# Attention items of a slot layer: GpSimd forms the variance from the even and odd halves of the bn statistics

**Profiler page.** One profiled execution on the slowest core, in us unless ns is written; L12 is line 12 of the kernel. 1 busy time (PEld: TensorE's weight loads), 2 busy tenths in 40 slices (PEclk: granted clock), 3 DMA queues, 4 the chain that ended last, 5 costly groups with the idle time before them and its releaser, 6 DMA issues.

```text
span 1160.1 us, 33506 instructions
## 1 busy us (share of the span) xinstructions
PE 956.2 (82%) x10789; PEld 754.2 (65%) x10789; DVE 774.4 (67%) x3165; ACT 566.4 (49%) x1787; POOL 504.9 (44%) x1033
## 2 busy tenths in 40 slices
PE   2899999999999997677817667567569999999998
PEld 1777777777777775424605445454458888888887
DVE  7755555565555544887799989899945555555555
ACT  2444444444444434256568888788652222222222
POOL 3198777777775315022385665847940000000000
PEclk9955555555555555698968878878659999999999
DMA  5000000000000010204000000000000000000000
GB/s 190 1 1 0 0 0 0 0 0 0 0 0 0 0 55 1 73 1 181 2 1 2 1 1 2 1 2 1 1 1 2 9 9 9 9 0 9 9 9 9
DMA packets 3880, 17.17 MB, mean 15 GB/s; under 512 B 1008, under 2 KB 1136, under 8 KB 3056
## 3 DMA queue, kind: packets, MB, share of 16 engines
q1 hardware_dynamic: 3824, 16.52, 3.7%
HBM read 14.42 MB, written 2.10 MB: 14 GB/s over the span
## 4 chain that ended last, share of the span: by engine, by line
PE 30%; DVE 16%; POOL 7%; issue 3%; ACT 3%; ACTq 0%; DVEq 0%; POOLq 0%; PEldq 0%
PE bank L1208 15%; PE bank L1201 10%; DVE bn L453 3%; DVE R L739 2%; POOL rs L466 2%; POOL rs L517 1%; DVE mv L457 1%; DVE ring L727 1%; POOL ring L526 1%; DVE ring L612 1%; DVE R L746 1%; POOL nm L464 1%; POOL ve L465 1%; DVE attn_top L716 1%; PE bank L1062 1%
## 5 line engine op out<-in xcount | busy, mean ns | idle before, releaser
L984 ACT ACTIVATE ring<-bank 128x512 f32<-128x512 f32 x128 | 76.5, 598 | 217.0 <-PE bank L1208 210.5
L1208 PE MATMUL bank<-zT_high_,weights_halves 128*128 x512 | 165.6, 405 | 6.5 <-DVEq L320 3.3
L803 DVE TENSOR_TENSOR ring<-ring,bank 128x512 f32<-128x512 f32 x128 | 88.1, 688 | 68.3 <-PE bank L1208 47.5
L1712 PEld LDWEIGHTS bank<-awb,W1B 128*128 128x128 f16 x4096 | 119.0, 104 | 22.2 <-issue 21.5
L1712 PE MATMUL bank<-awb,W1B 128*128 128x4 f16 x4096 | 129.6, 167 | 0.4 <-DVE awb L1543 0.4
L1201 PEld LDWEIGHTS bank<-W1B,ring 128*128 128x128 f32 x1024 | 123.1, 192 | 4.6
L1201 PE MATMUL bank<-W1B,ring 128*128 128x128 f32 x1024 | 123.4, 275 | 0.0
L791 DVE SCALAR_TENSOR_TENSOR X<-bank,R,X 128x128 f32 x256 | 72.1, 345 | 65.0 <-PE bank L1201 65.0
L1208 PEld LDWEIGHTS bank<-zT_high_,weights_halves 128*128 128x128 f32 x512 | 93.1, 191 | 24.0 <-issue 7.2
L1208 PE MATMUL bank<-zT_low,weights_halves 128*128 x256 | 101.0, 394 | 0.0
L1635 ACT ACTIVATE h<-bank,b_h 128x32 f32<-128x32 f32 x128 | 36.7, 287 | 111.3 <-PE bank L1730 111.3
(11 more groups left out here) (395 smaller groups left out, 2307.2 us busy)
## 6 DMA issues: line engine op xcount, KB each, us to landing
X<-x_dram SPq DMA_DIRECT2D x4, 512.0 KB, 5.7
R<-ctxT_dram SPq DMA_DIRECT2D x1, 2048.0 KB, 12.5
R<-ctx_tok_dram SPq DMA_DIRECT2D x1, 2048.0 KB, 7.7
R<-condb_dram SPq DMA_DIRECT2D x1, 2048.0 KB, 7.9
W1B<-wgu_dram SPq DMA_DIRECT2D x1, 2048.0 KB, 13.2
out_dram<-X SPq DMA_DIRECT2D x8, 256.0 KB, 2.0
W1B<-wgf_dram SPq DMA_DIRECT2D x1, 1024.0 KB, 4.6
W1B<-wdn_dram SPq DMA_DIRECT2D x1, 1024.0 KB, 15.2
```

The source lines that it names most:

```text
L803: tt(ring[2 + f][e % 2][:], ring[f][e % 2][:], bank[2 + f][:], ALU.mult).then_inc(S("prod"), 1)
L984: act.activation(ring[f][e % 2][:], bank[f][:], ACT.Silu).then_inc(S("ffn_silu"), 1)
L1208: last = mm(ps, wgu2[w_][:, e, at:at + P], zT2[z_][:, ds(n * 512, 512)], start=(i == 0), stop=(i == 2))
L1712: last = mm(psC[g][:, 4 * p:4 * p + 4], EWp[i][:, g * (BG // 2) + p, :], awb[g][:, 2 * p:2 * p + 2, :].rearrange("p b k -> p (b k)"), star ...
```

**Starting point.**

| what | value |
|---|---|
| time, median of 3 runs | 1162.68 us (1162.34 to 1164.6) |
| the profiled execution's own time, and its span | 1161.85 us, 1160.1 us |
| busy over the span: PE, VectorE, ScalarE, GpSimd | 82%, 67%, 49%, 44% |
| 700 to 720 us: busy VectorE, ScalarE, GpSimd, PE of 20 us | 18.59, 17.16, 10.08, 13.37 |
| 660 to 680 us: busy VectorE, ScalarE, GpSimd, PE of 20 us | 18.49, 15.24, 18.32, 12.58 |
| bn_aggr instructions at L457 between 571.5 and 844.6 us | 352, median 150 ns |

**Reference program.**

```python
def _ln(x, g, b):
    mu = jnp.mean(x, axis=-1, keepdims=True)
    var = jnp.mean(jnp.square(x - mu), axis=-1, keepdims=True)
    return (x - mu) * jax.lax.rsqrt(var + LN_EPS) * g + b
scale = D ** (-0.5)                       # D = 128
...
slots = q_mu + jnp.exp(q_logsig) * noise
for _ in range(T):                        # T = 3
    prev = slots
    q = _ln(slots, lnq_g, lnq_b) @ wq + bq
    logits = jnp.einsum('bnd,bkd->bnk', k, q) / scale
    attn = jax.nn.softmax(logits, axis=-1) + EPS_ATTN
    attn = attn / jnp.sum(attn, axis=1, keepdims=True)
    upd = jnp.einsum('bnk,bnd->bkd', attn, v)
    slots = upd @ wu + bu + prev
    h = _ln(slots, lnm_g, lnm_b) @ w1 + b1
    slots = jax.nn.gelu(h, approximate=False) @ w2 + b2 + slots
    slots = _ln(slots + x_cls[:, None, :], lnp_g, lnp_b)
```

**Modification.** For A items VectorE no longer runs bn_aggr, nor waits between bn_stats and it; GpSimd reads the six statistics and computes four times the variance plus EPS from the two halves: the squared difference of the means, plus 4/C times the sum of the two squared deviations, plus four times EPS. The root so found is half of what it was, and the logits' SCALE is doubled where they are used. Since GpSimd now reads the statistics buffer, VectorE waits for GpSimd's root of two items earlier ahead of bn_stats.

```diff
--- before.py
+++ after.py
@@ -513,7 +513,15 @@
                 done(pool, "z_stats", k)
                 if KINDS[k] in "NF":
                     own.do(pool.tensor_scalar(nm[0][u][:], mv[0][u][:, :, 0], -1.0, None, ALU.mult))
-                own(pool.tensor_scalar(ve[0][u][:], mv[0][u][:, :, 1], EPS, None, ALU.add))
+                if KINDS[k] == "A":
+                    mean_e, square_e, mean_o, square_o = (bn6[0][u][:, :, i] for i in (1, 2, 4, 5))
+                    own.do(pool.tensor_tensor(nm[0][u][:], mean_e, mean_o, ALU.subtract))
+                    own(pool.tensor_tensor(ve[0][u][:], square_e, square_o, ALU.add))
+                    own.do(pool.tensor_tensor(nm[0][u][:], nm[0][u][:], nm[0][u][:], ALU.mult))
+                    own(pool.tensor_scalar(ve[0][u][:], ve[0][u][:], 4.0 / C, 4.0 * EPS, ALU.mult, ALU.add))
+                    own(pool.tensor_tensor(ve[0][u][:], ve[0][u][:], nm[0][u][:], ALU.add))
+                else:
+                    own(pool.tensor_scalar(ve[0][u][:], mv[0][u][:, :, 1], EPS, None, ALU.add))
                 root = pool.tensor_tensor(rs[0][u][:], ve[0][u][:], mhalf[:], ALU.pow)
                 if KINDS[k] in "NF":
                     own(root)
@@ -680,7 +688,15 @@
                 elif kind == "F":
                     done(dve, "p_turned", k - NG)
                     own(tt(group(X, n), group(X, n), group(slots, n), ALU.add))
-                ln_stats(dve, own, "z", 0, nth(k, "NAMF"), n, u, slots if kind in "AM" else X)
+                m = nth(k, "NAMF")
+                if m >= 2 and [c for c in KINDS if c in "NAMF"][m - 2] == "A":
+                    after(dve, "z_rstd", m - 2)
+                if kind != "A":
+                    return ln_stats(dve, own, "z", 0, nth(k, "NAMF"), n, u, slots if kind == "M" else X)
+                after(dve, "z_rstd", nth(k, "NAMF") - 2)
+                for q in range(TPG):
+                    last = dve.bn_stats(bn6[0][u][:, q], one(slots, n * TPG + q))
+                last.then_inc(S("z_stats"), 1)
 
             def keep_v(k, n, u):
                 done(dve, "kv", k)
@@ -716,7 +732,7 @@
                 own(dve.tensor_reduce(ta4[u][:], bank[4 + u][:, 0:TPG * NS].rearrange("p (q s) -> p q s", s=NS),
                                       AX_X, ALU.max))
 
-                own(stt(ta4[u][:], ta4[u][:], SCALE, group(kb, n), ALU.mult, ALU.add))
+                own(stt(ta4[u][:], ta4[u][:], 2 * SCALE, group(kb, n), ALU.mult, ALU.add))
                 tt(mx[u][:], group(kb, n), ta4[u][:], ALU.subtract).then_inc(S("attn_max"), 1)
 
             def attn(k, n, u):
@@ -946,7 +962,7 @@
                 for q in range(TPG):
                     cs = slice(q * NS, (q + 1) * NS)
                     last = act.activation(ring[4][u][:, cs], bank[4 + u][:, cs], ACT.Exp, bias=mx[u][:, q:q + 1],
-                                          scale=SCALE, accum_out=sm[u][:, q:q + 1])
+                                          scale=2 * SCALE, accum_out=sm[u][:, q:q + 1])
                 last.then_inc(S("attn_exp"), 1)
 
             def gelu(k, n, u):
```

**Predicted.** The prediction took VectorE and GpSimd to set the item pipeline's pace by turns: 6.3 us saved on VectorE against 10.4 us lost on GpSimd at two turns, about 4 us slower, 1166.5 us, range 1160 to 1173 us.

**Outcome.** The edit cost 0.78% of the run time.

| | median | runs |
|---|---|---|
| before, measured beside it | 1163.14 us | 1162.34 to 1164.6 us |
| after | 1173.86 us | 1171.93 to 1175.35 us |

The ratio is 1.0078, with a 95% interval of 1.0059 to 1.0096: 0.8% slower, 9 us by the ratio. The forecast was 1166.5 us, 4 us slower, with 1160 to 1173 us as the range: the direction held, the forecast loss was less than half of the measured one, and the median lies just above the range. (The two medians of the table are 10.7 us apart; the ratio, applied to the 1162.68 us on which the forecast was built, gives 1171.7 us.) The profiled execution of after took 1171.93 us.

The account below looks back on a forecast made before the run.

Parts of the forecast that it names:

- Where the loss lies: Item pipeline, two turns from M to A: closing roots of the last four M items share steps with the first four A items.
- GpSimd's room elsewhere: Steps with little M work: GpSimd is busy 10.08 of 20 us, so it has room for the added operations.
- How large it is: GpSimd at the turns: 1.3 us more per A item, four steps at each of two turns, 10.4 us lost.
- The saving on VectorE: Where VectorE leads: about 0.45 us less per A item, eight in the first iteration, about three in each other, 6.3 us.
- The strongest other side: At the turns queues absorb half the added work; VectorE's saving counts in nearly all 24 items: 1157 us; chance of faster 0.18.

**Why the prediction was wrong in size.**

The main cause: at each of the two turns from M items (hidden layer) to A items (attention) GpSimd sets the pace, and the new operations lengthen its step from 4.93 to 6.30 us. With the change at those eight items alone the kernel lost 0.72% (interval 0.54 to 0.91%), with it at the sixteen others the time was 0.05% less than before (interval 0.20% less to 0.09% more). The whole change lost 0.78%.

- **Where the loss lies: right but for the first run of A items.** The prediction placed it at the two turns, where the roots of the last M items' closing normalization share GpSimd's steps with the first A items, and said that GpSimd's room elsewhere would absorb it. The two runs just named bear out both halves, as far as the times can tell. In the traces the room did not quite suffice in the first A run: GpSimd's roots follow each other there at 2.25 us, VectorE waits 3.5 us in all for the roots that the change makes it wait for, and from the first A item's statistics to the first M item's it takes 20.17 us, against 19.25 us before. The prediction put no loss there.
- **How large it is: right within a fifth.** It said four steps of 1.3 us at each turn, 5.2 us, and 10.4 us in all. By the ends of the closing roots, three steps grew by 1.4 us (4.89 to 6.31, 4.93 to 6.30, 4.93 to 6.31) and the fourth by 0.3 (4.29 to 4.61): it has no addition of the conditioning any more, so GpSimd had some room in it. That is 4.5 us at the first turn; over an iteration with the second turn the trace shows 77.25 against 73.13 us, 4.1 us. The two make 8.6 us, close to the 9 us by the ratio. That 1.3 us came so near is in part luck: it was put together from mean lengths of 270 to 320 ns, which no new operation at the turn has. They take 0.20 us, or 0.56 and 0.65 us beside VectorE's large operations.
- **The saving on VectorE: wrong, and this made the sum wrong.** The prediction took the four aggregations in each 4.31 us step, seen where VectorE leads, for those of A items, and counted 14 times 0.45 us, 6.3 us. They are M items' aggregations. By the lags (how many steps after an item's first stage each further stage of it runs), the logits' maxima and updates in that stretch belong to A items that began five to seven steps earlier; the items whose statistics are taken in the same steps are already the next kind. The A items of an iteration take theirs at the turn, where GpSimd leads (the last bn_stats of the second A run ends at 696.3 us, VectorE leads from 697.9 us on), and in the first run while the pipeline fills, where the chain of waits of the kernel before goes through the aggregations of five of the eight A items. After the change that stretch has the same four aggregations and the same 4.31 us.
- **What the saving was worth: 1.3 to 2.0 us instead of 6.3.** With the aggregations taken away and one operation on GpSimd as before, the ratio was 0.9988 (0.9973 to 1.0003), which can't be told from no change. With GpSimd's new work and the aggregations left in, it was 1.0076, the whole loss. The traces resolve more: from the first A item's statistics to the last F item's it took 241.48 us before and 239.52 us with the aggregations taken away; with GpSimd's new work, 252.13 us with the aggregations and 250.83 us without. Of the 2.0 us, 1.3 lie in the first A run. There VectorE, with the aggregations gone, finished its statistics sooner and then waited 1.18 and 0.46 us for TensorE's first two groups of logits, where it had waited 0.94 us and not at all before the change.
- **The strongest other side fell.** It had the saving count in nearly all 24 items and half the added work absorbed, 1157 us. Neither happened: the saving stayed at 2.0 us or less, and a turn lost 4.5 and 4.1 us where 5.2 were forecast.

The trace adds up to 4.5 and 4.1 us at the turns and 0.9 us in the first A run, 9.5 us, against 9.35 us over the whole pipeline. The step that failed is the saving, and in it the attribution of an instruction to an item: the row was read rightly, but the line of a helper that several kinds of item share was taken for the kind that was being changed. So 6.3 us were subtracted from the loss where 1.3 to 2.0 us came back; the 10.4 us less these make 8.4 to 9.1 us.

What stays open is whether less work on GpSimd would shorten the step at the turns below 4.93 us. With the aggregations taken away and GpSimd's work left small, the chain there alternates between GpSimd's roots and ScalarE's and TensorE's hidden layer, at nearly the same pace; no run took work off GpSimd.

**What to carry to other kernels.**

In a software pipeline a stretch is named by what is seen in it, but one step holds stages of several items of different kinds: work out from the lags which item an instruction belongs to before its time is counted as saved, above all where a helper gives all kinds one line. Then ask which engine leads in the very step that holds the work. Here 0.4 us were moved off an engine that waits in that step, onto one that has no idle time in it: over an iteration with its turn the added work cost 4.6 us, and the work taken away gave 0.4 us of it back.

**What the runs showed of the hardware beyond that.**

The same small GpSimd operation had two lengths. In the first A run, where roots follow each other, the new operations take 0.19 to 0.20 us each, and an item takes 2.25 us from root to root (608.25 to 610.50), against 1.33 and 1.41 us before the change (608.72 to 610.05 and on to 611.46): some 0.9 us more. At a turn the step grew by 1.37 us, and two of the five operations took 0.56 and 0.65 us. They end at 667.53 and 668.27 us, just behind VectorE's two affine operations of 128x512 elements, which end at 667.48 and 668.21 us and began a little before them (666.79 and 667.52 against 666.97 and 667.62). Before, GpSimd's operation that began inside the second affine operation was also long (0.54 us, ending at 667.54, the affine operation at 667.45). So some 0.5 us of the 1.37 us, an estimate from these steps, is GpSimd held up while VectorE works on large tiles; that VectorE causes it is read from the coinciding ends, and no run took the affine operations away.

The Trainium skill, page "SBUF — State Buffer", section "SBUF: two separate sides", says that VectorE and GpSimd share a port pair that one instruction holds as a whole, also where a VectorE operation with two SBUF inputs meets a GpSimd operation that reads SBUF. The affine operations have two such inputs, and the ends in the trace agree with it.
